# A pipelined four-layer network: image load and its sum, layer-1 output, weight mixing, row transfers and evictions in another order, and hidden products on two bank pairs

## Chip, core and metric

One core of one Trainium2 chip runs the whole program. The metric is the device time of one execution, in microseconds (us); lower is better. TensorE multiplies into PSUM, ScalarE and VectorE work on PSUM and SBUF, GpSimd (POOL) on SBUF alone, SyncE (SP) issues DMAs.

## What is computed

64 images of 96 channels x 28 x 28 (784 pixels or tokens) go through four layers, each image by itself:

```python
# layer 0: mixture of experts conv block
rw  = softmax(relu(mean(x) @ r_w1 + b) @ r_w2 + b)      # from the image's channel sums
h   = silu(bn1(exp_w @ x))                              # 96 -> 576 channels
h   = silu(bn2(depthwise5x5(h, sum_e rw[e] * dw_w[e])))
s   = sigmoid(se_w2 @ silu(se_w1 @ mean(h)))
x   = x + bn3((sum_e rw[e] * pw_w[e]) @ (h * s))
# layer 1: x = x + layer(groupnorm(x))
sim = window similarities (7x7) of normalised tokens; top 8 -> softmax -> weighted sum of tokens
e   = agg + layernorm(x);  out = e + w2 @ relu(w1 @ e)
# layer 2: t += attention by Fourier transform over the tokens;  t += quantised feed-forward
# layer 3: t += linear attention (6 heads);                      t += quantised feed-forward
```

## The kernel before

The program is a software pipeline over images. `one_pass(i, a, b, c, nxt, store)` is one round of it, ended by a barrier of all engines; a loop runs it for images 3 to 62, and passes before and behind it fill and drain the pipeline. In one pass four images are in work: part `a` is the depthwise convolution of image i, part `b` the rest of layer 0, layer 1 and the Fourier attention of the image before, part `c` the feed-forwards and the linear attention of the one before that, and `nxt` is the router, the expansion and the depthwise weights of image i + 1. In the pass of image 63, the last, `nxt` is off.

The order of work is written by hand for each engine, in one long list of calls; engines meet only at counting semaphores (`ready[...]`). Each engine runs its list in order, so an instruction that waits holds all behind it. What follows names the places that matter; line numbers are those of the profile.

- TensorE. `conv(upto)` (L449) fills the holes with convolution steps, 90 in a pass, in PSUM pair PA; ten steps make a group that ScalarE evicts (`keep("C", q)`, L804) to `accR`. `free` makes a group wait for the eviction of the turn two before it. `expand` (L478) also writes PA, evicted by `keep("E", j)` (L810). The similarity products (L645, one for each of seven tiles of 112 tokens) alternate between the two banks of PC and each waits for the masking of the tile two before it. `turn` and `weigh` (L672, L682) follow the probabilities. `turn_tokens` (L516) and `turn_back` (L523) are transposes around a layer norm; L563 is the Gram product of the linear attention. L729 multiplies for the Fourier attention, L741 are the Fourier products, L770 the inverse. `hidden(l, n)` (L422, three blocks) of a feed-forward writes PD each time, and waits for ScalarE's fp16 copy of the block before; `contract(l)` follows.
- ScalarE. Evictions, roots (`rstd`, L850 and L852), exponentials (L967), fp16 copies (L864), the SiLU of the convolution (L823). Late in the pass it also issues four of the eight row transfers (L1038) for the next pass.
- VectorE. In the order of the list: `scale_projections`, statistics of tokens (L1116, L1120), the group norm, the copy of half the normalised tokens (L1218), then **the image sum** (L1222) which waits for `x_loaded`, `rest(2)` (L1143 and L1146: bias, ReLU and fp8 cast of the first hidden block), the seven tiles of the similarity loop (mask L1230, maximum L1233), the picks (L1244), the softmax (L1257), ..., `rest(6)` (statistics and scaling of the third part's tokens, L1116 to L1129), **the layer-1 output** (L1274), **the mixing of the projection weights** (L1055, L1058), statistics and scaling of the turned output, `rest(10)`, a mirrored copy (L1284), the fold (L1290), ...
- GpSimd. Builds the convolution's matrices (L1356) from the tap weights, and adds some residuals.
- SyncE. Row transfers `move_rows` (L360, eight DMAs for two blocks), `move_sums(q)` (L368, L372: `accR` to `accC`), the next image (L385), the tap weights (L396), and at the end waits for all landings (up to L412). L1384 is the barrier.

## Time and profile before

| | |
|---|---|
| median of 3 runs | 8992.84 us (8966.19 to 9002.74) |
| profiled execution | 9010.29 us, of which the span is 9008.5 |
| mean granted TensorE clock | 0.896 of full |
| TensorE busy | 7372.5 us, 82% |
| VectorE / ScalarE / GpSimd busy | 49% / 41% / 28% |
| DMA | 437 MB, mean 49 GB/s |

Busy shares are means over a pass; what a pass costs is read along TensorE's timeline, where each line shows how long the engine stood before it and what released it. Lines of the same instruction in successive passes give the length of a pass. The clock of a stretch (1.00 is 2.4 GHz, 0.50 is 1.2 GHz) is in the windows.

### The profile page before, as it was taken

To read this page: it belongs to the slowest core of one execution; us is meant where nothing else is said; L and a number is where in the kernel's file an instruction comes from. 1 tells how busy PE (TensorE), PEld (TensorE's weight loads), DVE (VectorE), ACT (ScalarE), POOL (GpSimd) and SP (SyncE) were. 2 spreads that over 40 slices of the span, in tenths; PEclk is the share of its full clock that TensorE was granted. 3 is DMA by queue.
4 is the path that set the end of the run, shared out by engine and by line. 5 is a ranking of instruction groups with operands and counts; after the bars stand their busy time and mean duration, and the time that the engine had idled before them with its cause. 6 is when DMAs were issued, how large, how long until landed. Compare 5 with 4: busy or idle time off the path is not lost. (4 is left out here: it accounts for less than half of the span.)

```text
span 9008.5 us, 130877 instructions
## 1 busy us (share of the span) xinstructions
PE 7372.5 (82%) x47744; PEld 4711.0 (52%) x47744; DVE 4394.8 (49%) x13285; ACT 3721.7 (41%) x8843; POOL 2543.4 (28%) x2575
## 2 busy tenths in 40 slices
PE   5888888888888888888888888888888888888886
PEld 3555555555555555555555555555555555555554
DVE  2454454554544545545445445455454454454554
ACT  2334444444444444444434444444444444444443
POOL 3222232232232322322323223223223222232230
PEclk9888899999899989998989999899999889999997
DMA  4222223222222222232222222322222222223220
GB/s 83 50 43 56 43 47 57 44 48 54 39 55 44 49 54 45 47 57 38 53 43 50 56 43 47 57 44 49 54 40 54 46 47 56 43 48 56 44 47 6
DMA packets 766806, 437.03 MB, mean 49 GB/s; under 512 B 375793, under 2 KB 753923, under 8 KB 766556
## 3 DMA queue, kind: packets, MB, share of 16 engines
q1 hardware_dynamic: 697122, 380.77, 22.7%
q10 hardware_dynamic: 69632, 55.59, 3.2%
q8 instruction: 30, 0.49, 0.0%
q14 instruction: 22, 0.18, 0.0%
HBM read 25.01 MB, written 19.27 MB: 5 GB/s over the span
## 5 line engine op out<-in xcount | busy, mean ns | idle before, releaser
L1356 POOL TENSOR_TENSOR wmat<-c_diag,kerg 128x320 f32<-128x320 f32 x2304 | 2189.3, 976 | 4601.1 <-PE PA L449 3533.0
L449 PE MATMUL PA<-hR,wmat 128*64 128x196 f32 x23040 | 2462.2, 361 | 434.2 <-PEq L1384 343.4
L449 PEld LDWEIGHTS PA<-hR,wmat 128*64 128x64 f32 x23040 | 1681.9, 148 | 1170.9 <-issue 862.3
L804 ACT ACTIVATE accR<-PA 128x392 f32<-128x392 f32 x576 | 282.9, 491 | 1486.5 <-PE PA L449 1477.5
L645 PE MATMUL PC<-v 96*112 96x308 f32 (+2 forms) x896 | 397.0, 544 | 360.7 <-DVE big L1230 266.4
L823 ACT ACTIVATE accC<-accC,bn 128x784 f32<-128x784 f32 (+1 forms) x320 | 330.3, 1033 | 396.0 <-issue 203.2
L509 PE MATMUL PB<-accC,wps 128*96 128x448 f32 (+3 forms) x1280 | 465.8, 505 | 0.0
L864 ACT ACTIVATE room<-PD 128x784 f16<-128x784 f32 x384 | 312.2, 813 | 300.3 <-PE PD L422 296.8
L478 PE MATMUL PA<-xcur,c_exp_w 96*128 96x392 f32 x1024 | 412.3, 515 | 1.5 <-ACT h1p L810 1.3
L645 PEld LDWEIGHTS PC<-v 96*112 96x112 f32 x896 | 152.8, 213 | 496.1 <-DVE big L1230 300.1
L770 PE MATMUL PB<-c_idft,sq 99*96 99x393 f32 (+1 forms) x1024 | 403.4, 540 | 0.6 <-ACT sq L1022 0.6
L1066 DVE TENSOR_TENSOR sg<-PB,c_se_b 128x5 f32<-128x5 f32 x64 | 10.5, 165 | 745.1 <-PE PB L498 745.1
L810 ACT ACTIVATE h1p<-PA,bn 128x392 f32<-128x392 f32 x512 | 344.4, 678 | 66.0 <-PE PA L478 65.2
L1116 DVE BATCH_NORM_STATS2 st<-PD 98x6 f32<-98x96 f32 x1536 | 272.1, 252 | 200.2 <-PE PD L516 200.2
L1230 DVE TENSOR_TENSOR big<-PC,c_mask 112x308 f32<-112x308 f32 (+2 forms) x448 | 200.7, 448 | 322.8 <-PE PC L645 319.7
L741 PE MATMUL PC<-c_dft,big 99*96 99x393 f32 x1024 | 354.6, 499 | 1.8 <-DVE big L1290 1.6
L1143 DVE TENSOR_SCALAR room<-room,b1q 128x784 f16<-128x784 f16 x384 | 160.1, 417 | 388.9 <-ACT room L864 388.9
L741 PE MATMUL PB<-c_dft,big 99*96 99x393 f32 x1024 | 348.4, 492 | 0.0
L682 PE MATMUL PB<-big,vT 112*96 112x112 f32 (+1 forms) x2432 | 316.5, 268 | 19.3 <-ACT big L980 19.3
L422 PE MATMUL PD<-xq,w1q 96*128 96x392 fp8e5 x768 | 223.3, 377 | 132.4 <-ACT room L864 78.8
L858 ACT ACTIVATE xt<-PD,nm,r 98x96 f32<-98x96 f32 x768 | 268.0, 430 | 122.5 <-DVE nm L1126 122.5
L509 PEld LDWEIGHTS PB<-accC,wps 128*96 128x96 f32 (+1 forms) x1280 | 188.0, 162 | 247.2 <-issue 201.3
(218 smaller groups left out, 11986.9 us busy)
## 6 DMA issues: line engine op xcount, KB each, us to landing
hR<-h1p SPq DMA_DIRECT2D x768, 212.0 KB, 5.4
accC<-accR SPq DMA_DIRECT2D x512, 196.0 KB, 3.6
hR<-h1p ACTq DMA_DIRECT2D x256, 212.0 KB, 5.7
hR<-h1x SPq DMA_DIRECT2D x512, 53.0 KB, 5.6
kerg<-kernp SPq DMA_DIRECT2D x512, 50.0 KB, 2.4
xcur<-in_x SPq DMA_DIRECT2D x64, 294.0 KB, 5.6
out_dram<-xw SPq DMA_DIRECT2D x64, 294.0 KB, 2.6
accC<-accR SPq DMA_DIRECT2D x128, 98.0 KB, 2.6
```

Of the source, the lines that this page charges most:

```text
L449: ins = pe.matmul(PA[64 * t:64 * t + 64, bank("C", q), p % 2 * CW:(p % 2 + 1) * CW], wmat[:, p % WSLOTS, t, dx].rearrange("p c r -> p (c r ...
L478: ins = pe.matmul(dst, cst["exp_w"][:, j // 2 * 128:j // 2 * 128 + 128], phase_rows(xcur[:], j % 2), start=True, stop=True)
L509: m = pe.matmul(PB[0:C, r, 0:ACOL[r]], wps[0:kept, n, :], data, start=(n == 0), stop=(n == NB - 1))
L645: pe.matmul(PC[0:TT, t % 2, 0:kn], v[:, t * TT:(t + 1) * TT], v[:, k0:k0 + kn], start=True, stop=True).then_inc(ready["sims"], 1)
L682: m = pe.matmul(PB[0:C, t // 4, (t % 4) * TT:(t % 4 + 1) * TT], vT[0:n, t - 1 + j, :], pT[0:n, t, j, :], start=(j == js[0]), stop=(j == js ...
L741: m = pe.matmul(p[0:C, part, 0:NF], folded[:, j, half_c * C:(half_c + 1) * C], cst["dft"][:, j, part * NF:(part + 1) * NF], start=(j == 0) ...
L770: m = pe.matmul(PB[0:C, part, 0:NF], U[0:fn, part * NFT + j, :], cst["idft"][0:fn, part * NFT + j, :], start=(j == 0), stop=(j == NFT - 1))
L804: A(accR[:, n % ASLOTS, :], src, ACT.Identity).then_inc(ready["kept"], 1)
L810: A(hidden_rows(n), src.rearrange("p (s y x) -> p s y x", s=2, x=W), ACT.Silu, scale=bn1[:, 0, blk:blk + 1], bias=bn1[:, 1, blk:blk + 1]). ...
L823: m = A(y, y, ACT.Silu, scale=bn2[0:rows, 0, n:n + 1], bias=bn2[0:rows, 1, n:n + 1], accum_out=ssum[0:rows, n:n + 1])
L864: A(halves(h16[:, n, :]), pair(PD, 128), ACT.Identity).then_inc(ready[f"ffn{l}_h16"], 1)
L1356: m = gp.tensor_tensor(wmat[:, p % WSLOTS, t], cst["diag"][:].unsqueeze(1).unsqueeze(3).to_broadcast([128, K5, GC, ROUT]), taps.unsqueeze( ...
```

## The change

Only the order of work changes, and where one product writes; all instructions stay, apart from waits.

1. Image load: SyncE issues the next image's load ahead of `move_sums(2)`, not behind it. The image sum moves on VectorE from ahead of `rest(2)` into the similarity loop, behind tile 3's mask and the maximum of tile 2.
2. Layer-1 output: on VectorE from behind `rest(6)` to its middle, between the statistics and the scaling.
3. Weight mixing: on VectorE from behind the layer-1 output to behind the mirrored copy L1284.
4. Row transfers for the next pass: all eight on SyncE, none on ScalarE.
5. Evictions: ScalarE copies the normalised tokens (`v`) after two of the seven scalings of L941, not after all; the sixth convolution eviction (C 5) comes ahead of the exponentials, not between them.
6. Last feed-forward: the hidden products alternate between PD and PC, so that the second waits for nothing, and it is issued ahead of the fourth expansion; with the transfers gone from ScalarE, `silu_conv((0,))` follows the third copy.

The diff, cut:

```diff
+        def hidden_bank(l, n):
+            return PC if l == 1 and n == 1 else PD
...
-                        for s in range(0, RIN, 2 if n == 0 else 1):
+                        for s in range(RIN):
                             sp.dma_start(hR[s::RIN, ...], group_rows(n, s)).then_inc(ready[f"rows_moved{n}"], 16)
...
                         move_sums(1)
-                        move_sums(2)
                     if a and nxt:
                         ...
                         sp.dma_start(xcur[:], io["x"][bass.ds(i + 1, 1)]...)
                     if a:
-                        for q in range(3, 7):
+                        for q in range(2, 7):
                             move_sums(q)
...
# TensorE, hidden(l, n)
                         if n == 0:
                             pe.wait_ge(ready[f"ffn{l}_normed"], 1)
-                        else:
+                        elif l == 0:
                             pe.wait_ge(ready[f"ffn{l}_h16"], n)
-                        product(PD, w1q[l][:, n * 128:(n + 1) * 128], xq[:]).then_inc(ready[f"ffn{l}_h"], 1)
+                        elif n == 2:
+                            pe.wait_ge(ready[f"ffn{l}_h16"], 1)
+                        product(hidden_bank(l, n), w1q[l][:, n * 128:(n + 1) * 128], xq[:]).then_inc(ready[f"ffn{l}_h"], 1)
...
                     rest(16)
+                    rest(17)
                     expand((3,))
-                    rest(17)
                     rest(18)
...
# ScalarE
                         for t in range(NT):
+                            if t == 2:
+                                act.wait_ge(ready["xn_back"], 1)
+                                A(v[:, 0:4 * TT], PB[0:C, 0, 0:4 * TT], ACT.Identity).then_inc(ready["xn"], 1)
                             m = A(xln_t[:, t, :], vT[:, t, :], ACT.Identity, scale=rsb[:, t, 1:2], bias=nmb[:, t:t + 1])
                         m.then_inc(ready["xln_t"], 1)
-                        act.wait_ge(ready["xn_back"], 1)
-                        A(v[:, 0:4 * TT], PB[0:C, 0, 0:4 * TT], ACT.Identity).then_inc(ready["xn"], 1)
...
-                    keep("C", (4,))
+                    keep("C", (4, 5))
                     if b:
                         act.wait_ge(ready["top_bias"], 1)
                         for t in range(NT):
-                            if t == 2:
-                                keep("C", (5,))
...
                     rest(17)
-                    if nxt:
-                        act.wait_ge(ready["kept"], emptied("E", 3))
-                        for s in range(1, RIN, 2):
-                            act.dma_start(hR[s::RIN, 0:16, 0:RUN], group_rows(0, s)).then_inc(ready["rows_moved0"], 16)
-                    silu_conv((0,))
                     rest(18)
-                    silu_conv((1, 2))
+                    silu_conv((0, 1, 2))
...
# VectorE
+                    def pool_image():
+                        if not nxt:
+                            return
+                        if a:
+                            dve.wait_ge(ready["x_loaded"], 16)
+                        dve.tensor_reduce(pool[:], xcur[:], AX.X, ALU.add).then_inc(ready["pooled"], 1)
...
                             token_stats(tag, PD, st2, mv2)
+                            if k == 6:
+                                layer1_out()
                             scale_tokens(tag, xt2, PD, mv2, r2[:], nm2[:])
...
-                    if nxt:
-                        if a:
-                            dve.wait_ge(ready["x_loaded"], 16)
-                        dve.tensor_reduce(pool[:], xcur[:], AX.X, ALU.add).then_inc(ready["pooled"], 1)
                     rest(2)
...
                                 dve.max(top[:, t - 1, :], sim[:, t - 1, 0:window(t - 1)[1]]).then_inc(ready["top"], 1)
+                            if t == 3:
+                                pool_image()
                             if t == 4:
                                 rest(3)
...
                     rest(6)
-                    if b:
-                        dve.wait_ge(ready["l1_y"], 1)
-                        dve.wait_ge(ready["enh_x"], 1)
-                        dve.scalar_tensor_tensor(halves(xa[:]), pair(PC), cst["l1_b2"][:, 0:1], halves(ex), ALU.add, ALU.add)\
-                           .then_inc(ready["l1_out"], 1)
-                    mix_projections()
+                    if not c:
+                        layer1_out()
                     if b:
                         token_stats("fn", PC, stb, mvb)
...
                         dve.tensor_copy(normed[:, 1], PB[0:C, 1, HALF - 1::-1]).then_inc(ready["fn_normed"], 1)
+                    mix_projections()
```

`layer1_out()` is the block taken out above, as a function.

## Rows read from the trace of the kernel before

**Rows 1.** First line of the page.

```profile
span 9008.5 us, 130877 instructions
```

**Rows 2.** TensorE timeline: start us, us, engine line op out<-in xcount [idle before <-releaser].

```profile
284.43 0.50 PE L492 MATMUL PB<-ssum,c_se_w 128*24 128x1 f32 x10
...
5118.34 5.63 PE L449 MATMUL PA<-hR,wmat 128*64 128x196 f32 x40 [4.88 <-PEq L1384]
...
5254.91 1.58 PE L449 MATMUL PA<-hR,wmat 128*64 128x196 f32 x8 [4.94 <-PEq L1384]
...
8705.06 0.49 PE L492 MATMUL PB<-ssum,c_se_w 128*24 128x1 f32 x10
```

**Rows 3.** TensorE waits, whole run: waiter <- releaser: us total, times, longest.

```profile
PE PC L645 <- DVE big L1230: 266.4, 63, 4.7
```

**Rows 4.** TensorE timeline, stretch A of a typical pass.

```profile
5155.43 1.10 PE L645 MATMUL PC<-v 96*112 96x196 f32 x4 [1.51 <-ACT v L944]
...
5161.50 1.37 PE L645 MATMUL PC<-v 96*112 96x308 f32 x2 [4.30 <-DVE big L1230]
...
5170.45 0.63 PE L645 MATMUL PC<-v 96*112 96x224 f32 x2
...
5176.52 2.21 PE L449 MATMUL PA<-hR,wmat 128*64 128x196 f32 x24 [1.31 <-ACT accR L804]
```

**Rows 5.** VectorE timeline, same stretch: the image sum.

```profile
5159.27 0.96 DVE L1222 TENSOR_REDUCE pool<-xcur 96x1 f32<-96x784 f32 x1 [6.30 <-DMA xcur<-in_x]
```

**Rows 6.** TensorE timeline, same stretch in the last image's pass.

```profile
8736.57 1.10 PE L645 MATMUL PC<-v 96*112 96x196 f32 x4 [1.24 <-ACT v L944]
...
8738.62 0.77 PE L645 MATMUL PC<-v 96*112 96x308 f32 x2 [0.26 <-DVE big L1230]
...
8745.02 0.63 PE L645 MATMUL PC<-v 96*112 96x224 f32 x2
```

**Rows 7.** Windows: length, busy us (instructions) per engine, granted clock, DMA share, GB/s.

```profile
4467.00:4477.00 10.00, 8.23 (x28) 3.72 (x30) 4.66 (x12) 0.82 (x1) 1.77 (x2) 0.51 0.07 20
...
5160.00:5167.00 7.00, 5.50 (x20) 2.54 (x22) 3.60 (x10) 0.82 (x1) 1.78 (x2) 0.51 0.10 29
...
5198.00:5204.00 6.00, 6.00 (x36) 5.22 (x36) 5.86 (x19) 0.75 (x2) 3.62 (x3) 0.50 0.00 0
...
8730.00:8740.00 10.00, 8.16 (x72) 5.74 (x70) 5.82 (x12) 6.98 (x18) 4.38 (x5) 1.00 0.89 139
```

**Rows 8.** TensorE timeline, stretch B of the typical pass.

```profile
5198.00 1.52 PE L516 MATMUL PC<-c_ident,x 96*98 96x96 f32 x8 [2.77 <-DVE x L1274]
...
5206.54 0.85 PE L523 MATMUL PB<-c_ident,sq 98*96 98x98 f32 x8 [0.66 <-ACT sq L858]
...
5213.22 5.52 PE L741 MATMUL PC<-c_dft,big 99*96 99x393 f32 x16
```

**Rows 9.** VectorE timeline, stretch B of the typical pass.

```profile
5195.57 0.17 DVE L1126 SCALAR_TENSOR_TENSOR nm<-mv,r 98x8 f32<-98x8 f32 x1 [1.99 <-ACT r L852]
...
5198.35 3.83 DVE L1058 SCALAR_TENSOR_TENSOR wpw<-c_pw,rw,wpw 128x480 f32<-128x480 f32 x3
...
5207.78 0.55 DVE L1284 COPY xl<-PB 96x392 f32<-96x392 f32 x1
...
5211.34 1.82 DVE L1290 SCALAR_TENSOR_TENSOR big<-PB,rn 99x768 f32<-99x768 f32 x2 [3.01 <-PE PB L729]
```

**Rows 10.** End of the typical pass: SyncE's issues and wait, VectorE's last instruction.

```profile
5242.07 3.97 SPq L360 DMA_DIRECT2D hR<-h1p  x4
...
SPq L412 <- DMA hR<-h1p: 6.2, 1, 6.2
...
5251.32 0.97 DVE L1153 TENSOR_TENSOR xw<-xw,y 96x784 f32<-96x784 f32 x1
```

**Rows 11.** Mid-pass, last image: SyncE's eight row transfers, TensorE's wait for them.

```profile
8722.04 5.24 SPq L360 DMA_DIRECT2D hR<-h1p  x8
...
8734.12 1.22 PE L449 MATMUL PA<-hR,wmat 128*64 128x196 f32 x12 [0.22 <-DMA hR<-h1p]
```

12 lines of the change are left out of this document (9 added, 3 removed).

## The prediction, made before the changed kernel was run

> **What bounds the kernel now.** The page comes first: one program of 9008.5 us [rows 1], with TensorE the busiest engine but not a full one. The program is a row of passes, one per image, so the unit is the pass. The same instruction of the passes of images 2 and 63 starts at 284.43 and 8705.06 us [rows 2], which is (8705.06 - 284.43) / 61 = 138.04 us per pass. A typical pass runs from 5118.34 to 5254.91, 136.57 us [rows 2]; most passes are of this length, some are a few us longer. TensorE's timeline shows why a pass takes so long: its work is in a fixed order with holes, and each hole names a releaser. Over the run the largest that this change touches is the wait for the masked similarities, 266.4 us in 63 times [rows 3], and next to it that for the layer-1 output. So the time to read is TensorE's, in two stretches (similarities: A; layer-1 output to Fourier products: B), and at the end of the pass, where the barrier waits for the slowest engine or DMA.
>
> **Stretch A: the image sum.** The third similarity product (from 5161.50) waits 4.30 us [rows 4]. VectorE masks tile 0 only after the image sum, which starts when the image lands, at 5159.27 after 6.30 us of idling, and takes 0.96 [rows 5]. The change puts the sum behind tile 3 of the similarity loop. What is late next is ScalarE's fp16 copy of the first feed-forward's first hidden block: VectorE handles that before tile 0. The change puts ScalarE's copy of the normalised tokens ahead of five of the seven scalings, and so the first product comes up to 1.51 us [rows 4] sooner, but the seven scalings and both copies are the same work before the third product, so I book nothing for it. The pass of the last image has no next image, thus no sum: its first and third products start at 8736.57 and 8738.62, 2.05 us apart [rows 6]. On the typical pass this gives 5155.43 + 2.05 = 5157.48 in place of 5161.50: **4.0 us**. Then the clock: from the third to the seventh product the typical pass needs 5170.45 - 5161.50 = 8.95 us [rows 4], at a granted clock of 0.51 through 5160 to 5167 (the 1.2 GHz level, entered in the hole) [rows 7]; the last image's pass, at a clock of 1.00 (2.4 GHz) [rows 7], needs 8745.02 - 8738.62 = 6.40 [rows 6]: **2.55 us**. The sum's 0.96 us now lies between tiles 3 and 4. Products 5 to 7 wait only for the tile two before theirs and come every 1.6 us (6.40 / 4), against some 0.9 us of VectorE work per tile, which hides it; uncovered it would cost 0.96. The image has landed by then: the sum would start about 5161.1, 1.8 us after the landing at 5159.27 [rows 5], and its issue moves ahead of one issue of accumulated sums besides (0.6 us, for nothing). That queue entry, now behind the image, is not needed before the sixth eviction, more than 10 us later.
>
> **Evictions.** TensorE waits 1.31 us at 5176.52 for the sixth convolution eviction, which stands behind two of the exponentials on ScalarE [rows 4]. The change does it before them. Cost there: ScalarE stands until the convolution group is finished, with the seven exponentials queued behind it, about 0.15 us by the present order. TensorE goes on 1.2 us sooner, but then meets the transposed probabilities, which need all exponentials; these end only as much sooner as one eviction is out of their way. Bounds 0 and 1.31; I take **0.6**.
>
> **Stretch B: layer-1 output ahead, mixing behind.** The output is added at the end of the third stage's token scaling on VectorE, so TensorE stands 2.77 us before it can turn the output (5198.00) [rows 8]. In the new place its 1.02 us fit into the time in which VectorE waits for ScalarE's roots (1.99 us, until 5195.57 [rows 9]); nothing else moves, since TensorE has left the products it needs behind before its hole begins, at 5198.00 - 2.77 = 5195.2. Then the projection weights' mixing, 3.83 us in three steps [rows 9] after a first one of some 0.5, no longer stands ahead of the statistics of the turned tokens. What is late next is TensorE's Gram product, which waits for the scaled tokens (5195.57 and some 1.6 us of scaling, 5197.2); the turn now ends at 5196.1, so one hole of 2.77 becomes one of about 1.1; ScalarE copies two of its results before it takes the roots. Following that chain at full clock (turn 0.9, Gram 1.6, half turn 0.4, copies and roots 1.5, scaling 1.7) the turn back starts at about 5202.0 in place of 5206.54 [rows 8]: **4.6 us**, with bounds 2.8 (the wait alone) and 5.2 (all that VectorE's statistics gain). In this the clock counts too: 5198 to 5204 ran at 0.50 [rows 7]. **Given back:** the mixing now follows the mirrored copy (5207.78 + 0.55 - 4.6 = 5203.7) and ends at 5208.0; the fold behind it could have started at 5211.34 - 4.6 = 5206.74 [rows 9]. The Fourier products start at 5213.22, right upon the fold [rows 8], so they pay **-1.25 us**. Bounds 0 and -4.3 (the whole mixing). Its result is wanted only in the next pass.
>
> **The end of the pass.** After the last expansion is kept, SyncE and ScalarE issue four row transfers each from 5242.07 on, SyncE is through after 3.97 us and then waits 6.2 us for the landings, that is until 5252.2 [rows 10]; VectorE's last instruction ends at 5251.32 + 0.97 = 5252.3 [rows 10], and TensorE starts the next pass at 5254.91 [rows 2]. So rows and feed-forward end together. The change frees the feed-forward (two bank pairs, no issues of 3.9 us on ScalarE: VectorE through about 3 us sooner), and by the rows this buys **nothing**, for the transfers begin at the same event. That event comes later: the second hidden product is ahead of the fourth expansion, by about 0.3 us. And all eight go through SyncE's queue. Where that is so already, in mid-pass, the first is issued at 8722.04 and TensorE, waiting for them, goes on at 8734.12 [rows 11]: 12.1 us, with other transfers queued behind, against 10.2 here. Between 0 and -1.9 I take -0.4, as in the end nothing is queued behind. Together **-0.7 us**.
> By the Trainium skill (DMA: Bandwidth & Descriptors, "Issuing engines are not separate DMA queues") all issuing engines feed the same 16 DMA engines, and issuing from several only saves issue time. By that rule the single queue costs nothing here and the sum would be 61 x 0.4 = 24 us lower; rows 10 and 11 differ by more than that, which I keep in the range.
>
> **Sum.** 4.0 + 2.55 + 0.6 + 4.6 - 1.25 - 0.7 = 9.8 us: 136.57 becomes 126.75. The long passes differ by low-clock stretches in these same places, such as 10 us at 0.51 from 4467 [rows 7], against 7 in the typical pass; with the holes gone I expect no long ones. 61 x (138.04 - 126.75) = 689 us, and by my estimate some 18 us in the five passes at both ends that have only some of these holes. The profiled execution took 9010.3 us: 9010.3 - 707 = 8303. It is 0.2% above the median of the runs (8992.84), so the median after is **8287 us**.
>
> **Rivals.** (1) The clock falls anyway. The smaller holes (1.1 and 1.25 us in B; 0.5 and 1.1 around the turn in A) lie close together. For it: the typical pass drops in B after 2.77 us of standing. Against: the last image's pass keeps 1.00 [rows 7] through holes of 1.24 and 0.26 [rows 6]. Price: one low stretch as now, about 2.5 us per pass, 153 us: 8440. The Trainium skill (TensorE: Matmul & The Clock Gate, "Part 4: PE-mode transpose") says that transposes do not count as busy for the clock in the same way, and what TensorE does between these holes is largely transposes; that rule would give this rival. Chance 0.15. (2) The single queue lands as in mid-pass: 1.9 + 0.3 in place of 0.7, 92 us more: 8380. Chance 0.10. (3) The mixing is hidden by nothing, 4.3 in place of 1.25: 8470. Against it, the products between copy and fold take 3 us. Chance 0.04. (4) Slower: the image sum stands in the middle of an in-order queue. If the image landed after about 5161, every us more would hold VectorE, then all later products, and 1 us per pass would be lost for each. Landing is at 5159.27 in front of that, so it decides only from 1.8 us later on, and cancels the whole gain only from 13 us later: 9000 and more. Chance 0.02. (5) Better: the mixing is covered, the single queue costs nothing, and TensorE keeps the full 1.31: 2.4 us less, 8140. Chance 0.07. That leaves 0.62 for the forecast.
>
> **Range and chances.** From the forecast with half of case 5 (8190) to case 1 (8440), which takes in case 2; outside lie cases 3 and 4, most of 5 and some of the forecast's own error. About 0.5% (45 us) is what can be told from no change here; every case but 4 is beyond it, and I leave 0.01 for cancellation: faster 0.97, same 0.01, slower 0.02.
>
> **What the profile after would show.** Steps hold if the wait for the masked tile falls from 4.3 to about 1.1 us, the sum stands behind tile 3 with no DMA wait, the clock is 1.00 from the first similarity to the inverse transform, the wait for the layer-1 output is gone and one of 1.1 before the Gram product has come, the Fourier products wait about 1.2 us for a fold that follows the mixing, and SyncE's wait for rows is still the last before the barrier, with VectorE done 3 us before. I am wrong if the clock shows 0.50 in A or B, if rows land more than 11 us after their first issue, or if the passes are still of several lengths.

## The result, and the profile after

Four executions of the changed kernel took 8418.6 to 8535.2 us, median **8485.8**; the kernel before, beside them, 8995.7 (8966.2 to 9002.7). The ratio is **0.943** (95% interval 0.936 to 0.951): faster by 5.7%, where 7.8% were forecast (8287 us, range 8190 to 8440). An execution over 1.5% above the fastest one of its kernel is called slow and left out of the ratio; in all that follows this befell two executions of one version, u_copy. The profiled execution took 8418.6 us, 591.7 less than the profiled one of before. The prediction's sum for it was 707.

The first line of the page after; behind it, the wait that headed the argument [rows 3], which was 266.4:

```profile
span 8416.8 us, 130877 instructions
```

The list of waits (us in total, times, longest):

```profile
PE PC L650 <- DVE big L1242: 72.6, 63, 1.2
```

The lines of the kernel moved by a few: L495 is L492 of before, L452 L449, L650 L645, L519 L516, L568 L563, L526 L523, L746 L741, L364 L360. L1242 is the mask, L1052 the image sum, L1302 the fold, L1063 the mixing.

TensorE's timeline after: four successive starts of a pass (those of L452 with a wait of over 9 us), and between them the lines that answer to [rows 2, 4, 8]; first and last, the instruction with which [rows 2] measured the mean pass:

```profile
278.13 0.49 PE L495 MATMUL PB<-ssum,c_se_w 128*24 128x1 f32 x10
...
4254.06 4.19 PE L452 MATMUL PA<-hR,wmat 128*64 128x196 f32 x24 [9.66 <-PEq L1396]
...
4293.81 1.37 PE L650 MATMUL PC<-v 96*112 96x308 f32 x2 [1.16 <-DVE big L1242]
...
4304.92 0.63 PE L650 MATMUL PC<-v 96*112 96x224 f32 x2
...
4328.90 0.87 PE L519 MATMUL PC<-c_ident,x 96*98 96x96 f32 x8
...
4342.85 5.52 PE L746 MATMUL PC<-c_dft,big 99*96 99x393 f32 x16
...
4384.99 1.25 PE L452 MATMUL PA<-hR,wmat 128*64 128x196 f32 x6 [9.65 <-PEq L1396]
...
4424.14 0.77 PE L650 MATMUL PC<-v 96*112 96x308 f32 x2 [1.17 <-DVE big L1242]
...
4430.54 0.63 PE L650 MATMUL PC<-v 96*112 96x224 f32 x2
...
4435.59 2.21 PE L452 MATMUL PA<-hR,wmat 128*64 128x196 f32 x24 [0.29 <-ACT accR L809]
...
4454.52 0.87 PE L519 MATMUL PC<-c_ident,x 96*98 96x96 f32 x8
4457.13 2.50 PE L568 MATMUL PD<-xt 98*97 98x97 f32 x16 [1.74 <-ACT xt L863]
...
4469.71 5.52 PE L746 MATMUL PC<-c_dft,big 99*96 99x393 f32 x16
...
4511.85 5.36 PE L452 MATMUL PA<-hR,wmat 128*64 128x196 f32 x40 [9.65 <-PEq L1396]
...
4581.10 0.87 PE L519 MATMUL PC<-c_ident,x 96*98 96x96 f32 x8
...
4597.69 5.52 PE L746 MATMUL PC<-c_dft,big 99*96 99x393 f32 x16
...
4639.89 6.18 PE L452 MATMUL PA<-hR,wmat 128*64 128x196 f32 x40 [9.71 <-PEq L1396]
...
8121.31 0.50 PE L495 MATMUL PB<-ssum,c_se_w 128*24 128x1 f32 x10
```

The pass from 4384.99 is the forecast one: it lasts 126.86 us, and 126.75 were forecast. Piece by piece, against the typical pass of before:

| piece of the pass | before | after | difference | forecast |
|---|---|---|---|---|
| start to third similarity product | 43.16 | 39.15 | -4.01 | -4.0 |
| third to seventh product | 8.95 | 6.40 | -2.55 | -2.55 |
| seventh product to Fourier products | 42.77 | 39.17 | -3.60 | -3.95 (0.6 + 4.6 - 1.25) |
| Fourier products to next start | 41.69 | 42.14 | +0.45 | +0.7 |
| sum | 136.57 | 126.86 | -9.71 | -9.8 |

That the sum fits so well is partly luck. The clock in this pass is not 1.00 all through, as was forecast: it stands at the 1.2 GHz level for 3.4 us in stretch B, which costs 1.24 us (15.19 in place of 13.95, below). The mixing in turn does not pay the 1.25 us that were booked for it. In a second profile of the same kernel (after2, below) one pass in mid-loop has a clean clock in both stretches, and it takes 125.71 us.

But the mean pass is (8121.31 - 278.13) / 61 = 128.58 us, 1.83 more than the forecast's, and 61 x 1.83 = 112 us is nearly all that the profiled execution lacks (591.7 against 707). The next pass takes 128.04 from start to start, the one before 130.93; measured at L495, the passes are of 126.6, 128.8 and 130.3 us, each length about a third of them. The windows show why (columns as in [rows 7]):

```profile
4293.00:4304.00 11.00, 10.19 (x34) 4.42 (x34) 5.86 (x13) 2.13 (x4) 1.78 (x2) 0.53 0.23 47
4420.00:4431.00 11.00, 9.35 (x63) 4.94 (x59) 6.97 (x16) 5.20 (x11) 3.12 (x4) 1.00 0.57 102
4456.00:4460.00 4.00, 2.87 (x20) 2.86 (x20) 2.79 (x19) 1.24 (x5) 1.22 (x2) 0.70 0.09 19
4582.00:4588.00 6.00, 4.29 (x26) 3.88 (x28) 3.33 (x21) 2.46 (x8) 1.81 (x3) 0.66 0.12 33
4330.00:4340.00 10.00, 7.20 (x64) 6.14 (x65) 7.24 (x31) 5.33 (x16) 3.39 (x4) 1.00 0.07 20
```

The granted clock (the first number behind the POOL column) falls to the 1.2 GHz level in stretch A (4293 to 4304) in one kind of pass, and in stretch B (for 3.4 us from 4457.6 on, or 6.8 from 4583.8 on) in the others: 21 of the 61 passes are low in A and not in B, 39 in B and not in A, and one in neither. The wait of 1.16 us before the third product stands in nearly all of them, with the clock falling behind it in some and not in others. In stretch A it costs 11.11 us from the third to the seventh product in place of 6.40. In stretch B, from the turn L519 to the Fourier products, it costs 16.59 (from 4581.10) or 15.19 (from 4454.52) in place of the 13.95 of the pass from 4254.06. No wait of over 1.74 us stands in either stretch, as far as the passes shown go.

VectorE after, in the pass from 4384.99: the image sum without a wait, the small negated mean, the mixing, the fold.

```profile
4427.65 0.95 DVE L1052 TENSOR_REDUCE pool<-xcur 96x1 f32<-96x784 f32 x1
...
4454.89 0.67 DVE L1131 SCALAR_TENSOR_TENSOR nm<-mv,r 98x8 f32<-98x8 f32 x1 [0.42 <-ACT r L857]
...
4465.23 2.23 DVE L1063 SCALAR_TENSOR_TENSOR wpw<-c_pw,rw,wpw 128x480 f32<-128x480 f32 x3
4467.84 1.82 DVE L1302 SCALAR_TENSOR_TENSOR big<-PB,rn 99x768 f32<-99x768 f32 x2 [0.38 <-PE PB L734]
```

The fold waits for TensorE, no longer for the mixing, which takes 2.23 us for three steps in place of 3.83 [rows 9]. The end of the pass answers to [rows 10], first SyncE's wait, then SyncE's issues and VectorE's last instruction in the timeline:

```profile
SPq L415 <- DMA hR<-h1p: 5.1, 1, 5.1
```

```profile
4498.86 5.26 SPq L364 DMA_DIRECT2D hR<-h1p  x8
...
4504.51 0.97 DVE L1169 TENSOR_TENSOR xw<-xw,y 96x784 f32<-96x784 f32 x1
```

The last row lands at 4498.86 + 5.26 + 5.1 = 4509.2, VectorE is through at 4505.5: the landing alone bounds the end.

### The profile page after: what moved, and what is told of

Same layout as the page of the kernel before. It is cut to its first block and busy times, and to the rows that moved or that the text cites. A ratio compares the mean times of both kernels' runs of the same rounds, so it can differ in the third digit from the quotient of the medians.

```text
span 8416.8 us, 130877 instructions
## 1 busy us (share of the span) xinstructions
PE 7093.8 (84%) x47744; PEld 4567.1 (54%) x47744; DVE 4329.4 (51%) x13285; ACT 3695.2 (44%) x8843; POOL 2469.0 (29%) x2575
## 5 line engine op out<-in xcount | busy, mean ns | idle before, releaser
L1368 POOL TENSOR_TENSOR wmat<-c_diag,kerg 128x320 f32<-128x320 f32 x2304 | 2123.8, 948 | 4226.9 <-PE PA L452 3280.3
L452 PE MATMUL PA<-hR,wmat 128*64 128x196 f32 x23040 | 2418.8, 357 | 663.3 <-PEq L1396 636.4
L452 PEld LDWEIGHTS PA<-hR,wmat 128*64 128x64 f32 x23040 | 1663.2, 146 | 1352.0 <-issue 1017.1
L650 PE MATMUL PC<-v 96*112 96x308 f32 (+2 forms) x896 | 358.8, 499 | 72.6 <-DVE big L1242 72.6
L775 PE MATMUL PB<-c_idft,sq 99*96 99x393 f32 (+1 forms) x1024 | 368.9, 502 | 0.6 <-ACT sq L1024 0.6
L746 PE MATMUL PC<-c_dft,big 99*96 99x393 f32 x1024 | 356.2, 500 | 1.5 <-DVE big L1302 1.2
L746 PE MATMUL PB<-c_dft,big 99*96 99x393 f32 x1024 | 348.4, 492 | 0.0
L1242 DVE TENSOR_TENSOR big<-PC,c_mask 112x308 f32<-112x308 f32 (+2 forms) x448 | 200.0, 446 | 187.8 <-PE PC L650 183.1
L687 PEld LDWEIGHTS PB<-big,vT 112*96 112x96 f32 (+1 forms) x2432 | 260.4, 164 | 57.3 <-ACT big L982 49.0
L869 ACT ACTIVATE room<-PD 128x784 f16<-128x784 f32 x320 | 261.4, 817 | 67.3 <-PE PD L425 65.5
L1271 DVE SCALAR_TENSOR_TENSOR big<-big 112x308 f32<-112x308 f32 (+2 forms) x448 | 286.0, 705 | 0.0
```

The lines of the kernel that those rows point to most:

```text
L452: ins = pe.matmul(PA[64 * t:64 * t + 64, bank("C", q), p % 2 * CW:(p % 2 + 1) * CW], wmat[:, p % WSLOTS, t, dx].rearrange("p c r -> p (c r ...
L650: pe.matmul(PC[0:TT, t % 2, 0:kn], v[:, t * TT:(t + 1) * TT], v[:, k0:k0 + kn], start=True, stop=True).then_inc(ready["sims"], 1)
L687: m = pe.matmul(PB[0:C, t // 4, (t % 4) * TT:(t % 4 + 1) * TT], vT[0:n, t - 1 + j, :], pT[0:n, t, j, :], start=(j == js[0]), stop=(j == js ...
L746: m = pe.matmul(p[0:C, part, 0:NF], folded[:, j, half_c * C:(half_c + 1) * C], cst["dft"][:, j, part * NF:(part + 1) * NF], start=(j == 0) ...
L775: m = pe.matmul(PB[0:C, part, 0:NF], U[0:fn, part * NFT + j, :], cst["idft"][0:fn, part * NFT + j, :], start=(j == 0), stop=(j == NFT - 1))
L1271: dve.scalar_tensor_tensor(prb[:, t, 0:kn], rep[:, t, 0:kn], PICKED - 1.0, prb[:, t, 0:kn], ALU.is_ge, ALU.mult).then_inc(ready["prob"], 1)
```

## The experiments

My theory after the result: small holes (1.16 us before the third product, 1.74 before the Gram product) still drop the clock, now in one place, now in the other. The rival: the clock falls for a reason outside these holes, so that closing them gains their own length and no more.

### Closing the holes: fix_a, fix_b, fix_ab, fix_abp

```diff
# fix_a, VectorE: first hidden block behind tile 1's mask
-                    rest(2)
                         for t in range(NT):
                             ...
+                            if t == 1:
+                                rest(2)
# fix_b, TensorE: three convolution steps into the hole ahead of the Gram product
                         turn_tokens(PC, xa[:], "fn")
+                    conv(75)
                     rest(7)
-                    conv(74)
+                    conv(76)
                     rest(8)
                     rest(9)
-                    conv(76)
+                    conv(78)
# fix_ab: both.  fix_abp: both, and on GpSimd, ahead of its scaling of the layer-1 output
+                            gp.wait_ge(ready["la_step"], 3)
```

> The changed kernel with one more move on VectorE: bias, ReLU and fp8 cast of the first hidden block go behind tile 1 of the similarity loop, so that tile 0 is masked as soon as its product is there. In the changed kernel the third product waits 1.16 us for that mask. Theory 1 (small holes still drop the clock): the wait of 1.16 is gone in every pass, and with it the stretch of some 10 us at a clock of about 0.5 around the similarities that one pass in three has (4293 to 4304, clock 0.53, where the third to seventh product take 11.1 in place of 6.4 us). No pass of 130.3 us is left; the mean pass is 1.16 + 4.7 / 3 = 2.7 us shorter (128.7 to 126.0), about 165 us less than the changed kernel: ratio to the kernel before about 0.925. Theory 2 (the clock falls for a reason outside these holes): only the 1.16 us go, 71 us, ratio 0.936, and the low stretch stays in one pass of three.

> The changed kernel with convolution steps moved on TensorE: three of them stand between the turn of the layer-1 output and the Gram product, where it waits 1.74 us, one (not two) behind that product, two before the turn back, two (not four) before the next product of the linear attention. Theory 1 (small holes drop the clock): the clock is 1.00 from the turn to the Fourier products in every pass, so the stretches of 3.4 and 6.8 us at 0.5 to 0.66 around 4456 and 4583 are gone; from the turn to the Fourier products every pass needs what the clean ones need, 13.95 us, less up to 1.2 us of filling (the passes of 126.6 need 15.2, those of 128.8 need 16.6). The stretch around the similarities may become more frequent or stay. Mean pass 126.0 to 127.0, 100 to 165 us less than the changed kernel, ratio 0.925 to 0.932. Theory 2: the low stretches stay where they are; at most the filled 1.2 us of the hole are won, 73 us, ratio 0.935.

> Both moves together (first hidden block behind tile 1, convolution steps ahead of the Gram product). Theory 1: all passes of one length, no clock under 1.00 between the first similarity product and the inverse transform, low clock only around the end of a pass; a pass of 125.4 (short pass 126.6 less 1.25 for its 3.4 us of low clock) less 1.16 and up to 1.2 us: 123.0 to 124.3, total 8090 to 8210, ratio 0.90 to 0.913, and little spread between executions. Theory 2: passes of several lengths as before, 71 + 73 us less than the changed kernel, ratio about 0.927.

> As the version with both moves, and GpSimd starts its scaling of the layer-1 output only when VectorE has written the small negated mean of the linear attention's tokens. In the changed kernel that small operation takes 0.67 us beside the GpSimd operation, and 0.17 without one, and ScalarE's and VectorE's scalings of the tokens wait for it. Theory 1: 0.5 us sooner at the Gram product, thus up to 0.5 us per pass (30 us) less than the version with both moves, or nothing where the convolution steps fill that time anyway. Theory 2 (both engines are merely busy at once and do not hold each other up): no change of that operation's 0.67 us.

| version | median us (lowest to highest) | ratio to before (95%) |
|---|---|---|
| fix_a | 8185.9 (8182.7 to 8202.2) | 0.912 (0.909 to 0.915) |
| fix_b | 8380.0 (8358.4 to 8390.8) | 0.934 (0.930 to 0.937) |
| fix_ab | 8161.6 (8152.6 to 8168.4) | 0.909 (0.906 to 0.912) |
| fix_abp | 8163.3 (8130.8 to 8185.1) | 0.909 (0.905 to 0.912) |

fix_a alone wins 300 us on the changed kernel (8485.8), 4.9 us per pass, by taking away a wait of 1.16 (3.6 per pass between the two profiled executions). That is more than the 165 us expected: the low stretches of 6.8 us in B are gone too, which I had not counted on. A window of fix_a, and TensorE's timeline in it:

```profile
3550.00:3560.00 10.00, 9.39 (x68) 5.54 (x66) 6.90 (x16) 6.08 (x13) 4.39 (x5) 1.00 0.84 139
```

```profile
3554.01 0.88 PE L629 MATMUL PB<-c_ident,rn 112*96 112x112 f32 x7 [0.49 <-ACT rn L949]
3554.72 0.68 PE L650 MATMUL PC<-v 96*112 96x308 f32 x2
```

The third product follows the turn at once, the clock stays at 1.00 in stretch A in every pass, and two lengths are left: 123.9 where B is clean as well, 125.6 with a low stretch of 3.4 us there (37 of 61 passes). fix_b wins 106 us, which is no more than its hole and some clock: 14 of its 61 passes still drop in A (from 4893 a clock of 0.52), and 40 drop in B, as many as in the changed kernel (39), only later, behind the turn back. My expectation of a clean B was wrong there; it comes only with both. Windows over stretches A and B of fix_ab, and TensorE's timeline in B:

```profile
4158.00:4172.00 14.00, 13.39 (x104) 7.87 (x100) 10.58 (x21) 7.24 (x17) 7.48 (x8) 1.00 0.76 121
4195.00:4205.00 10.00, 7.78 (x74) 6.18 (x73) 7.23 (x31) 4.95 (x15) 4.09 (x5) 1.00 0.07 20
```

```profile
4197.23 1.58 PE L568 MATMUL PD<-xt 98*97 98x97 f32 x16 [0.60 <-ACT xt L864]
...
4201.89 0.85 PE L526 MATMUL PB<-c_ident,sq 98*96 98x98 f32 x8 [0.81 <-ACT sq L864]
...
4208.56 5.52 PE L747 MATMUL PC<-c_dft,big 99*96 99x393 f32 x16 [0.67 <-DVE big L1305]
```

In no pass of its loop is the clock under 1.00 between the similarities and the inverse transform, and the executions lie within 16 us. The passes take 123.4 to 125.3: what is left varies at the pass end, where a low-clock stretch of 10.2 or 13.7 us remains. Here B gains by its clock alone: filling the hole before the Gram product opened one of 0.67 before the Fourier products. On fix_a, fix_ab wins only 24 us: its passes lose the low stretch in B, but take 124.4 in the mean where those of fix_a that are clean in both stretches take 123.9.

So the rival falls: 300 us can't come from a wait of 1.16 us by its own length (71 us), and with no low clock left in A and B the total is well under the forecast of 8287. What is shown is that these two moves together end the low stretches, not that a hole of a given length starts one; ab_copy below speaks against that. In these stretches TensorE does the same transposes as before, so the prediction's reading by the Trainium skill (TensorE: Matmul & The Clock Gate, "Part 4: PE-mode transpose"), that transposes count less, can't be enough for a drop; what they add to one beside a hole no run here shows.

fix_abp: the small operation takes 0.17 us, as expected, so VectorE and GpSimd do hold each other up. It gains nothing: in 24 of 61 passes a low stretch of 3.4 to 6.8 us is back behind the turn back (timeline of VectorE and TensorE, and a window).

```profile
2461.63 0.17 DVE L1132 SCALAR_TENSOR_TENSOR nm<-mv,r 98x8 f32<-98x8 f32 x1 [0.42 <-ACT r L858]
...
2468.04 0.85 PE L526 MATMUL PB<-c_ident,sq 98*96 98x98 f32 x8 [0.81 <-ACT sq L864]
```

```profile
2469.00:2473.00 4.00, 3.18 (x11) 2.85 (x11) 3.26 (x6) 0.75 (x2) 0.00 (x0) 0.63 0.00 0
```

### Undoing parts of the change: u_img, u_l1mix, u_mix, u_rows

```diff
# u_img, VectorE (and move_sums(2) ahead of the image load on SyncE again)
+                    pool_image()
                     rest(2)
                     ...
-                            if t == 3:
-                                pool_image()
# u_l1mix: both behind rest(6), as before.  u_mix: the mixing alone
-                            if k == 6:
-                                layer1_out()
                     rest(6)
+                    layer1_out()
+                    mix_projections()
                     token_stats("fn", ...)
                     ...
-                    mix_projections()
# u_rows, ScalarE (SyncE issues every other row of the first block again)
                     rest(17)
+                    for s in range(1, RIN, 2):
+                        act.dma_start(hR[s::RIN, 0:16, 0:RUN], group_rows(0, s))...
+                    silu_conv((0,))
                     rest(18)
```

> The changed kernel with part 1 undone: image load behind the third move of sums, image sum ahead of the first hidden block. By the prediction's step on stretch A the third similarity product comes 4.0 us later and the clock is at the lower level from there to the seventh product in every pass, 2.55 us: 61 x 6.55 = 400 us more than the changed kernel (8486), 8885. Since the changed kernel has a low stretch there in one pass of three anyway, and passes with a low stretch there are clean in stretch B, my theory now (small holes drop the clock) expects less: 4.0 and 0 to 2.55 us, 8730 to 8885. Rival (the image sum was hidden anyway and the gain came from the other parts): under 60 us, below 8546.

> The changed kernel with parts 2 and 3 undone: layer-1 output and mixing of the weights behind the third part's token scaling on VectorE, ahead of the statistics of the turned output. By the prediction's step on stretch B: 4.6 us for it less 1.25 given back, 3.35 per pass, 204 us more: 8690. My reading of the changed kernel's trace (the mixing delays nothing there, the fold waits for TensorE) expects the full 4.6 or somewhat less: up to 8766. Rival (what shortened stretch B was the clock alone, which the cleared stretch A restored): under 100 us, below 8586.

> The changed kernel with part 3 alone undone: the mixing again ahead of the statistics of the turned output, the layer-1 output in its new place. In the changed kernel the four mixing steps take 2.7 us and stand where VectorE would wait for the transform's first products. In the old place they delay statistics, roots, scaling and the turn back by 2.7 (alone) to 4.3 us (3.83 + 0.46, beside GpSimd's matrices). Theory (the mixing costs nothing in its new place): 61 x 2.7 to 4.3 = 165 to 262 us more, 8650 to 8750. Rival (the prediction's 1.25 is paid somewhere in the changed kernel): 61 x (1.5 to 3.0) = 90 to 185 us more, 8575 to 8670.

> The changed kernel with part 4 undone: four of the eight first row transfers issued by ScalarE again, ahead of its SiLUs. In the changed kernel the last of the eight lands 10.36 us after the first issue, 10.2 in the kernel before. Theory (the landing bounds the end of the pass and the single queue costs it 0.15 us): 9 us less than the changed kernel, no measurable difference. The prediction took 0.4: 24 us less, 8462. Rival (one queue costs 1.9 us as in the middle of a pass): 116 us less, 8370. Second rival (ScalarE's issuing, 3.9 us, delays the feed-forward beyond the landing): slower than the changed kernel.

| version | median us | ratio to before (95%) | more than the changed kernel (8485.8) |
|---|---|---|---|
| u_img | 8709.3 | 0.974 (0.971 to 0.976) | +223 |
| u_l1mix | 8642.8 | 0.966 (0.964 to 0.968) | +157 |
| u_mix | 8570.6 | 0.958 (0.956 to 0.960) | +85 |
| u_rows | 8353.6 | 0.933 (0.931 to 0.935) | -132 |

These four ran in another session than the changed kernel, and the kernel before, beside them, took 8951.5 us, 44 less than there. So the last column holds to some tens of us only. By the ratios the four differences are +271, +204, +130 and -93 us; by the mean pass of the profiled executions (133.23, 132.01, 130.95 and 127.64 us, against 128.58) they are +284, +209, +145 and -57.

u_img costs 3.7 to 4.7 us per pass, near its 4.0 us of wait: all its passes have a low stretch in A (133.1 us long, most of them), but then 59 of 61 have none in B, as expected for clocks that hang together. u_l1mix costs the 204 us that the prediction booked, by ratio and profile, and less by the medians. u_mix stays under the 165 us that I expected by every count (85 to 145 us), about in the range of its rival; so it does not show by itself that the mixing costs nothing in its new place, for which the trace above speaks. And u_rows came out up to 2.2 us per pass better, close to the rival (single queue 1.9 us). Its profile doesn't bear that rival out. Passes of the same kind are nearly as long as in the changed kernel (126.5, 128.8 and 130.3 in both, to within 0.14 us); what has changed is how many there are of each: 6 of 61 take 130.3 us in place of 20, and 12 take 127.0, with only 3.4 us of low clock in A. On the changed kernel, then, no part can be priced to better than the clock allows. The next runs therefore stand on fix_ab.

### The same edits where the clock is steady: after2, ab_rows, ab_hid, ab_evict

after2 is the changed kernel itself. The others are fix_ab with part 4, part 6 or part 5 undone.

```diff
# ab_hid, TensorE: all hidden products on PD, each waiting for the copy before, and
+                    expand((3,))
                     rest(17)
-                    expand((3,))
                     rest(18)
# ab_evict, ScalarE
-                            if t == 2:
-                                A(v[:, 0:4 * TT], PB[0:C, 0, 0:4 * TT], ACT.Identity)...
                         m.then_inc(ready["xln_t"], 1)
+                        A(v[:, 0:4 * TT], PB[0:C, 0, 0:4 * TT], ACT.Identity)...
...
-                    keep("C", (4, 5))
+                    keep("C", (4,))
                         for t in range(NT):
+                            if t == 2:
+                                keep("C", (5,))
```

> The changed kernel itself again, beside the three below. Its four executions so far took 8418.6 to 8535.2 us while every version with one part undone or one move added stayed within 20 to 35 us. If the number of passes of 128.8 and 130.3 us differs from one execution to the next (clock caught in different places), the spread of over 60 us comes back: median 8440 to 8520, and passes of the same three lengths in the profile. If the first four were disturbed by something outside, all lie within 35 us of each other.

> The version with both moves (8161.6 us, no low clock between the similarities and the inverse transform) with part 4 undone: four of the eight first row transfers issued by ScalarE. From the last kept expansion to the first convolution product of the next pass the changed kernel needs 13.09 us in the mean, its version with the transfers on two queues 12.90. Theory (single queue costs 0.2 us per pass, the other 120 us between these two were clock): 12 us less, 8150, not measurable. Rival (the single queue costs the whole 2.1 us of 132 / 61): 8030.

> The version with both moves with the last feed-forward as in the kernel before: all hidden products on PD, the second one behind the fourth expansion. By the prediction's step on the pass end (rows bound it, the freed feed-forward buys nothing, the later fourth expansion costs 0.3 us): 61 x 0.3 = 18 us less, 8143. Rival (the feed-forward ends together with the rows, so that a slower one is late): VectorE's last instruction in the changed kernel ends 3.7 us ahead of the last landing; if it is late now, up to 3 us x 61 = 183 us more, 8345.

> The version with both moves with part 5 undone: the copy of the normalised tokens after all seven scalings, the sixth eviction between the exponentials. By the prediction's step (0.6 us for the eviction, nothing for the copy): 37 us more, 8198. My reading of the traces (the first similarity product comes earlier in its pass by up to 1.5 us and with tile 0 masked at once this now counts): up to 2.1 us, 128 us more, 8290. Rival (ScalarE's order is free, other waits cover it): 8162.

| version | median us (lowest to highest) | ratio to before (95%) |
|---|---|---|
| after2 | 8471.8 (8429.8 to 8488.5) | 0.946 (0.943 to 0.949) |
| ab_rows | 8130.2 (8125.6 to 8133.5) | 0.908 (0.906 to 0.911) |
| ab_hid | 8139.4 (8127.5 to 8140.6) | 0.909 (0.907 to 0.911) |
| ab_evict | 8304.0 (8296.4 to 8307.9) | 0.928 (0.925 to 0.930) |

The changed kernel repeats itself, with its spread of 59 us, where these three variants keep within 8 to 13. The single queue costs 31 us here (0.5 us per pass; by the ratios the intervals overlap), not 132. I put the other 100 us of u_rows down to the clock, as its passes of 130.3 us are fewer. The 0.5 lies near the prediction's 0.4. It agrees with the Trainium skill (DMA: Bandwidth & Descriptors, "Issuing engines are not separate DMA queues"), by which several issuers save issue time alone: in the changed kernel SyncE issues for 5.26 us, in the kernel before two engines side by side for 3.97 [rows 10]. ab_hid is 22 us faster where 18 were forecast, but by the ratios it can't be told from fix_ab (0.909 both), and its low stretch at the pass end is shorter (6.8 or 10.2 us, mean clock 0.960 in place of 0.947). So what the later fourth expansion costs by itself is not shown. Its pass end, SyncE's wait and the timeline:

```profile
SPq L415 <- DMA hR<-h1p: 5.4, 1, 5.4
```

```profile
1247.28 5.29 SPq L364 DMA_DIRECT2D hR<-h1p  x8
...
1253.79 0.97 DVE L1168 TENSOR_TENSOR xw<-xw,y 96x784 f32<-96x784 f32 x1
```

With one bank pair VectorE is through at 1254.8, still 3.2 us before the landing at 1258.0: the freed feed-forward buys nothing, as predicted. Part 5 is worth 142 us, 2.3 per pass, where the prediction booked 0.6. Of this the sixth eviction has 0.79 us: from the seventh similarity product to the turn ab_evict needs 24.77 us, fix_ab and ab_copy (below) 23.98.

### What was still open: u_copy, ab_copy, ab_mix, best1

u_copy and ab_copy move only ScalarE's copy of the normalised tokens back (the first half of ab_evict's diff), in the changed kernel and in fix_ab. ab_mix is u_mix's edit in fix_ab. best1 is fix_ab with parts 4 and 6 undone.

> The changed kernel with only ScalarE's copy of the normalised tokens back behind all seven scalings. The prediction booked nothing for this move, as scalings and copy are the same work before the third similarity product. Theory P (nothing): 8472 within its own spread. Theory Q (the move lets VectorE mask tile 0 earlier, so that a part of the 1.5 us reaches the third product, and with it the clock): 0.5 to 1.5 us per pass and more or longer low-clock stretches, 8500 to 8600. Since the image sum no longer stands ahead of the mask, the first product's time counts.

> The version with both moves (8161.6) with only that copy back. In the version with all of part 5 undone the third product came 0.92 us later behind the turn of the normalised tokens (5.50 against 4.58 us), and the wait for the sixth eviction was 1.32 in place of 0.29 us. Theory Q: 0.9 us for the copy, 56 us more, 8218, and low-clock stretches of 3.4 us back behind the Gram product in some passes, another 0 to 60 us. Theory R (most of the 2.3 us per pass belongs to the eviction): 8162 to 8185.

> The version with both moves with part 3 undone: the mixing ahead of the statistics of the turned tokens. Statistics are 2.7 to 3.0 us later (0.46 to 0.75 and 2.23); the turn back behind them waited 0.80 us and 1.0 us was the fold's, so TensorE's hole there grows to about 3 us. Theory: direct loss 2.7 us, 165 us, 8325, plus low clock behind that hole in part of the passes, up to 2.5 us more: 8325 to 8480. Rival (the prediction's 1.25 is paid in the new place, so the difference is smaller): 61 x 1.4 = 88 us, 8250.

> The version with both moves, with parts 4 and 6 undone together: first rows issued by SyncE and ScalarE, the last feed-forward's hidden products on one bank pair and the second behind the fourth expansion. Alone they gave 31 and 22 us less than 8161.6. Theory (landing bounds the end of the pass, both shift it): 0.27 + 0.29 us per pass, 34 us less at least, sum of both measured 53 us: 8109 to 8128. Rival (with ScalarE issuing for 3.9 us and one bank pair, the feed-forward ends behind the landing): its 3 us reach the barrier at least in part, as in the kernel before, where VectorE's last instruction and the landing ended together; no gain or up to 0.5 us per pass slower, 8160 to 8190.

| version | median us (lowest to highest) | ratio to before (95%) |
|---|---|---|
| u_copy | 8435.7 (8411.3 to 8589.2) | 0.938 (0.934 to 0.942) |
| ab_copy | 8273.9 (8269.0 to 8275.0) | 0.921 (0.917 to 0.925) |
| ab_mix | 8601.0 (8596.2 to 8613.5) | 0.958 (0.954 to 0.962) |
| best1 | 8113.0 (8109.6 to 8116.6) | 0.903 (0.900 to 0.907) |

In fix_ab the copy is worth 112 us, 1.8 per pass: about 0.9 of wait (by the 5.50 against 4.58 us above), the rest clock, for ab_copy drops to the low level behind the turn back in 47 of 61 passes. TensorE's timeline in one of them, and a window of each stretch:

```profile
1193.26 1.10 PE L650 MATMUL PC<-v 96*112 96x196 f32 x4 [1.53 <-ACT v L950]
...
1232.45 0.85 PE L526 MATMUL PB<-c_ident,sq 98*96 98x98 f32 x8 [0.81 <-ACT sq L864]
```

```profile
1184.00:1200.00 16.00, 14.35 (x124) 9.53 (x122) 11.18 (x35) 9.72 (x24) 7.77 (x8) 1.00 0.90 152
1234.80:1238.20 3.40, 3.40 (x13) 3.02 (x12) 2.01 (x3) 0.81 (x1) 0.00 (x0) 0.51 0.00 0
```

This bears on the theory. In stretch A a wait of 1.53 us, longer than the 1.16 that fix_a took away, leaves the clock at 1.00, in all passes. In stretch B the clock falls with the same waits as in fix_ab, where it does not fall. So the length of a hole doesn't decide by itself; something ahead of it in the pass counts as well.

In the changed kernel six of u_copy's eight executions say that the same copy is worth nothing (theory P): their median is 8425.5, some 50 us the other way. The other two, the profiled one among them, took 8567.5 and 8589.2 us; in the profile, runs of passes of 136.6 us (low clock in A and B) alternate with passes of 126.7. It is one program with two rhythms. Whether the copy in its new place guards against the slower one is not shown; after2's profile has a single pass of that kind (136.5 us).

ab_mix costs 439 us, 7.2 per pass, against an expected 2.7 to 5.2. VectorE, GpSimd and TensorE in its timeline, and the window behind the hole:

```profile
1133.39 2.51 DVE L1061 TENSOR_SCALAR wpw<-c_pw,rw 128x480 f32<-128x480 f32 x1
1135.93 2.23 DVE L1064 SCALAR_TENSOR_TENSOR wpw<-c_pw,rw,wpw 128x480 f32<-128x480 f32 x3
...
1132.11 3.52 POOL L1371 TENSOR_TENSOR wmat<-c_diag,kerg 128x320 f32<-128x320 f32 x4
...
1142.52 1.51 PE L526 MATMUL PB<-c_ident,sq 98*96 98x98 f32 x8 [4.87 <-ACT sq L864]
...
1152.60 2.88 PE L747 MATMUL PC<-c_dft,big 99*96 99x393 f32 x8
```

```profile
1142.00:1151.00 9.00, 7.66 (x30) 6.72 (x32) 1.21 (x4) 2.21 (x7) 0.00 (x0) 0.50 0.00 0
```

The first step of the mixing takes 2.51 us beside GpSimd's matrices, where without them it takes 0.46; the turn back waits 4.87 us where fix_ab waits 0.81, and behind this hole the clock is at the lower level for some 10 us in nearly every pass: from the turn back to the Fourier products 10.08 us (1142.52 to 1152.60) in place of 6.67 (4201.89 to 4208.56). So 4.1 us of hole, half of which comes from GpSimd, and 3.4 of clock make up the 7.2, nearly.

best1 wins 49 us on fix_ab, about the sum of both single gains (53). The landing still comes last at the end of its pass, but only by 0.3 us: 1243.92 + 4.03 of issues + 6.3 of waiting = 1254.25 against VectorE's 1252.95 + 0.97 = 1253.92.

### One step further: best2

```diff
# ScalarE, rest(7), on top of best1
                                 A(gram, PD[0:C + 1, 0, 0:C + 1], ACT.Identity)...
+                                rstd("fn", 2, rsb[0:KT, :, 0], mvb[0:KT, :, 1])
                             act.wait_ge(ready["la_back"], k - 6)
...
-                        rstd("fn", 2, rsb[0:KT, :, 0], mvb[0:KT, :, 1])
+                        if not c:
+                            rstd("fn", 2, rsb[0:KT, :, 0], mvb[0:KT, :, 1])
```

> The version of 8113 us (both moves, parts 4 and 6 undone) with ScalarE's two roots of the turned output's statistics ahead of its copy of half the turned tokens (0.49 us), behind the copy of the Gram product. Theory (ScalarE's order holds the turn back, whose wait is 0.8 us): up to 0.4 us sooner at the turn back and at everything behind it, 61 x 0.4 = 24 us, 8089; the copy that is now later (0.5 us) releases a product that TensorE meets ahead of the turn back and may open a hole there. Rival (the statistics themselves, on VectorE, end last, not the queue): no change or up to 30 us slower, 8113 to 8143.

**8066.9 us** (8064.0 to 8073.7), ratio **0.896** (0.894 to 0.898): 46 us less than best1, more than the 24 expected. The wait of 0.8 before the turn back is gone, and all passes of the loop are of one length, 122.88 us in the mean, 122.7 to 123.0 one by one.

```profile
882.52 5.29 PE L452 MATMUL PA<-hR,wmat 128*64 128x196 f32 x40 [4.97 <-PEq L1405]
...
1005.47 5.26 PE L452 MATMUL PA<-hR,wmat 128*64 128x196 f32 x40 [4.99 <-PEq L1405]
...
1079.92 0.85 PE L526 MATMUL PB<-c_ident,sq 98*96 98x98 f32 x8
```

## Why the prediction was wrong, step by step

- **The image sum (4.0 us)**: right, 4.01 in the forecast's kind of pass. The sum waits for nothing behind tile 3, and u_img shows the wait come back.
- **The clock in stretch A (2.55 us)**: right to the digit in two passes of three (-2.55), and wrong in the third, which needs 11.11 us there, more than the 8.95 of before.
- **Stretch B (4.6 less 1.25)**: with the evictions, -3.60 in place of -3.95. Two terms were off. The mixing pays nothing, not 1.25: behind the mirrored copy it runs without GpSimd's matrices beside it and takes 2.23 us, not 3.83. And the hole before the Gram product is 1.74, not 1.1, of which 0.5 comes from the small operation ahead of the scaling: it now falls beside GpSimd and takes 0.67 in place of 0.17 us (fix_abp). Where the clock is clean, in the pass from 4254.06, the piece takes 37.93 us (4304.92 to 4342.85) in place of 42.77: -4.84, better than forecast. The 3.4 us at the low clock in the forecast's pass take that back; so its total came out near the forecast by two errors that cancel.
- **Evictions (0.6)**: nearly right. The sixth eviction's wait fell from 1.31 to 0.29, and the move is worth 0.79 us (ab_evict against ab_copy). Booking nothing for the copy is borne out in the changed kernel (six of u_copy's eight executions), wrong once tile 0 is masked at once (ab_copy).
- **The end of the pass (-0.7)**: -0.45 measured. The single queue costs 0.5 at most, near the 0.4 booked. For the later fourth expansion (0.3) no run has a price apart from the clock. The freed feed-forward buys nothing, as forecast.
- **The step that failed**: "with the holes gone I expect no long ones", and a clock of 1.00 all through. This put the loss by the clock at nothing. The holes weren't gone, they were smaller, and the clock fell to the 1.2 GHz level in A or B in 60 of 61 passes. I had looked at the last image's pass, which stays at 1.00 through holes of 1.24 and 0.26 [rows 6], and took one such stretch for the rule. The same pass does fall in stretch B, behind its wait of 2.77 us for the layer-1 output (0.50 from 8772 to 8778), which the argument left out. What happened is rival 1 in mechanism and size (2.5 us forecast; in the profiled execution 1.83 over the forecast's pass and 2.9 over a clean one, and at the median about 1.1 more), which I gave a chance of 0.15 while three facts in the trace of before spoke for it: several lengths of pass, the typical pass dropping in B after 2.77 us, and the new holes I had worked out myself.
- **The range**: its lower end is a slip. The forecast with half of case 5 is 8287 - 73 = 8214, not 8190. The measured time lies beyond the other end.

I can't say from these runs why the clock of one execution falls into passes of 130.3 us more often than another's. That the two stretches hang together is shown (u_img, fix_b against fix_ab); by what rule, and which property of a hole makes the clock fall behind it, is open.

## What to carry to other kernels

Once the large waits are gone, list the small ones that are left in the same stretch, and put into the range that each may cost its own length plus a low-clock stretch. Here removing a wait of 1.16 us won 4.9 us per pass, while one of 1.53 us in ab_copy left the clock alone, so it is a risk and not a fixed price. Several lengths of pass in the profile, or executions that spread by 1%, are the sign that the clock is caught in different places. An edit priced on such a kernel can come out several times too large (the queue: 132 us in u_rows, 31 in ab_rows) or with the other sign (the copy: u_copy about 50 us faster, within the changed kernel's spread, ab_copy 112 slower). Price edits on a version whose passes are all alike, compare passes of the same kind, and close a hole by reordering the engine that releases it before filling it with other work: here the filling moved the hole, the reordering removed it.

## What the hardware showed that I had not expected

- The clock can fall for up to 10 us behind waits as small as 1.16 us (with one of 0.49 before it), and for 3.4 to 6.8 us where no wait is over 0.82 (stretch B of fix_b, fix_abp and ab_copy). But a wait of 1.53 us can leave it at 1.00 (stretch A of ab_copy), and so can the 1.16, in 39 of 61 passes of the changed kernel. No length of a hole divides the two.
- A drop in one place changes whether there is one 30 us later: in the changed kernel's first profile no pass is low in both stretches. Closing the hole in B alone left drops there (40 of 61 passes), closing that in A alone as well (37), closing both removed them.
- VectorE beside GpSimd: 0.67 against 0.17 us for an operation on 98x8 elements, 3.83 against 2.23 for three on 128x480, 2.51 against 0.46 for the first step of the mixing. The Trainium skill (GPSIMD Engine Reference, "8. Key points") says that the two share SBUF interfaces, with contention for operations with two SBUF inputs or in a two-port mode; the trace agrees that they hold each other up, down to operations of a few elements.
